# A two-layer transformer tower: attention, a transposed shared FFN and the routed experts in one block

## What was changed

Attention, shared FFN and routed stage become functions that return one body for each engine, and a single block calls them one after the other; their buffers are carved out of one arena, in which the experts' weights lie over attention's buffers. Their load waits for attention's last logits. The shared FFN is turned round: 4 groups of 512 tokens, hidden rows in 5 chunks of 128 and one of 64 (done in two halves of the tokens), so that gate and up come out with hidden on the partitions and the down products read them without a transpose. Gate and up of the first four chunks, and the gate of a fifth, are placed among attention's last tiles. Rows are scattered ahead of the tags. The first product of the last layer's weights stays in the routed stage, the second one goes to the final stage. There, image 0 is summed on VectorE, image 1 on GpSimd after image 0's normalization, the power of 0.5 is replaced by a product, and images 1 to 3 are loaded inside the stage.

```diff
+def gate_order(pe):                # gathered here from attention's tensor(pe, sh), k is its iteration
+    k == NT - 1:  gate(0), up(0) after out_project(k - 1); gate(1) after router(k - 2); up(1) after weights_of_values(k)
+    k == NT:      gate(2) after values(k - 1); up(2) after x2_transpose(k - 2); gate(3), up(3) after router(k - 2)
+    k == NT + 1:  gate(4) after x2_transpose(k - 2)
 # ScalarE: silu(0) and silu(1) in iteration NT, silu(2) and silu(3) in NT + 1
 # VectorE: product(0), (1), (2) in iteration NT, product(3) in NT + 1
...
+    def pair(n):
+        return 1 if n < LEAD else n % 2
+    def products(n, out, first):
+        g, j = chunk(n)                                  # 6 chunks a group, GT = 4 tiles a group
+        for c in range(KD):
+            cols = slice(first + j * P, min(first + (j + 1) * P, first + HS))
+            if j < FULL:
+                last = nc.tensor.matmul(out, ws12[:, c, cols], x2T_all[:, GT * g:GT * (g + 1), c, :],
+                                        start=c == 0, stop=c == KD - 1)
+            else:
+                for a in range(2):
+                    t = GT * g + a * GT // 2
+                    last = nc.tensor.matmul(out[REST * a:REST * (a + 1), :], ws12[:, c, cols],
+                                            x2T_all[:, t:t + GT // 2, c, :], start=c == 0, stop=c == KD - 1)
+        return last
+    def down(pe, g, half):
...
+        for a, i in enumerate((half, half + GT // 2)):
+            for j in range(FULL):
+                nc.tensor.matmul(pY[a], hT[:, (g * (FULL + 1) + j) % RING, i * P:(i + 1) * P], ws3[:, j, :],
+                                 start=j == 0, stop=False)
+        for a in range(2):
+            rows = slice(REST * a, REST * (a + 1))
+            last = nc.tensor.matmul(pY[a], hT[rows, (g * (FULL + 1) + FULL) % RING, half * P:(half + 1) * P],
+                                    ws3[rows, FULL, :], start=False, stop=True)
+    def tensor(pe):
+        up(pe, LEAD)
+        for n in range(LEAD + 1, UN):
+            g, j = chunk(n)
+            gate(pe, n)
+            up(pe, n)
+            if n == LEAD + 1:
+                count_slots(pe)
+            if g > 0 and j < 2:
+                down(pe, g - 1, j)
+    def weights(sp):
+        sp.wait_ge(att["lg_ok"], NT)
+        sp.dma_start(keep["w12"], io["w12"]).then_inc(keep["w_in"], 16)
...
 # routed stage, TensorE
+        sh.down(pe, G - 1, 0)
         pe.wait_ge(keep["w_in"], 32)
...
-            run(pe, step)
+        step(-2, 0, -1)
+        sh.down(pe, G - 1, 1)
+        run(pe, step, -1)
...
 # final stage, VectorE
+            def first_sums():
+                dve.wait_ge(h_in[0], 48)
+                v.tensor_tensor(ysum[:], yin[:, 0, 0], yin[:, 0, 1], ALU.add).then_inc(s["ys_ok"], 1)
+                dve.wait_ge(s["ys_ok"], 1)
+                v.tensor_tensor(hs[:, 0], hin[:, 0], ysum[:], ALU.add).then_inc(s["hs_ok"], 1)
```

More of the change, by code:

```diff
@@ L3 @@
 from concourse import mybir
+from collections import namedtuple
 from contextlib import ExitStack
@@ L33 @@
 HK = [P, P, HE - 2 * P]
+HS = 2 * HE
+FULL = HS // P
+REST = HS - FULL * P
+G = 4
+GT = NT // G
+GN = GT * P
+HALF = GN // 2
+UN = G * (FULL + 1)
+LEAD = 4
+ARENA = 22000
+RING = 8
 TOP = 2
@@ L56, in has, with __init__, __call__ @@
     return not isinstance(k, int) or lo <= k < hi
+SimpleStage = namedtuple("SimpleStage", "sync tensor scalar gpsimd vector")
+SharedStage = namedtuple("SharedStage", "weights store gate up down tensor silu scalar product vector gpsimd")
+class Carver:
+    def __init__(self, arena, at=0):
+        self.arena, self.at = arena, at
+    def __call__(self, name, shape):
+        size = math.prod(shape[1:])
+        part = self.arena[:, self.at:self.at + size]
+        self.at += size
+        assert self.at <= ARENA, name
+        axes = [f"a{n}" for n in range(len(shape) - 1)]
+        if len(axes) == 1:
+            return part
+        return part.rearrange(f"p ({' '.join(axes)}) -> p {' '.join(axes)}", **dict(zip(axes, shape[1:])))
@@ new lines, in gated_unit_buffers @@
+def gated_unit_buffers(nc, ctx, sb, ps):
+    u = {
+        "xT": sb("xT", [P, 2, KD, P]), "sil": sb("sil", [P, 2, HE]), "h": sb("h", [P, 2, HE]),
+        "hT": sb("hT", [P, KH, P]),
+        "gate": [ps[:, 512:512 + HE], ps[:, 2560:2560 + HE]], "up": [ps[:, 1024:1024 + HE], ps[:, 1536:1536 + HE]],
+        "pHT": ps[:, 2048:2048 + KH * P], "y": [ps[:, 0:D], ps[:, 3072:3072 + D]],
+        "pXT": ps[:, 3584:3584 + KD * P],
+    }
+    for n in "gate_mm up_mm h_tr y_mm xT_ok sil_ok h_ok hT_ok y_ok".split():
+        u[n] = ctx.enter_context(nc.semaphore("ro_" + n))
+    return u
@@ new lines, in tensor_gate, with tensor_up @@
+def tensor_gate(nc, pe, u, n, par, w):
+    ge(pe, u["xT_ok"], n + 1)
+    ge(pe, u["sil_ok"], n - 1)
+    for c in range(KD):
+        last = nc.tensor.matmul(u["gate"][par], u["xT"][:, par, c, :], w(c)[0], start=c == 0, stop=c == KD - 1)
+    last.then_inc(u["gate_mm"], 1)
+def tensor_up(nc, pe, u, n, par, w):
+    ge(pe, u["h_ok"], n - 1)
+    for c in range(KD):
+        last = nc.tensor.matmul(u["up"][par], u["xT"][:, par, c, :], w(c)[1], start=c == 0, stop=c == KD - 1)
+    last.then_inc(u["up_mm"], 1)
@@ new lines, in tensor_transpose_h, with tensor_down @@
+def tensor_transpose_h(nc, pe, u, n, par, ident):
+    ge(pe, u["h_ok"], n + 1)
+    ge(pe, u["hT_ok"], n)
+    for c in range(KH):
+        last = nc.tensor.transpose(u["pHT"][0:HK[c], c * P:(c + 1) * P], u["h"][:, par, c * P:c * P + HK[c]], ident[:])
+    last.then_inc(u["h_tr"], 1)
+def tensor_down(nc, pe, u, n, par, w3):
+    ge(pe, u["hT_ok"], n + 1)
+    ge(pe, u["y_ok"], n - 1)
+    for c in range(KH):
+        last = nc.tensor.matmul(u["y"][par], u["hT"][0:HK[c], c, :], w3(c), start=c == 0, stop=c == KH - 1)
+    last.then_inc(u["y_mm"], 1)
@@ L215, in scores @@
[L215 to L240, removed]
@@ L256, in values @@
[L256 to L295, removed]
@@ L297, in cw_logits @@
[L297 to L303, removed]
-                else:
-                    ge(pe, s["cwT_mm"], 2 * t + 1)
-                for j in (2 * part, 2 * part + 1, 2 * part + 4, 2 * part + 5):
-                    rows = rows_of(j)
-                    last = mm(Y[:, at(j):at(j) + P], qc[rows, j, :], kT[rows, j // 4, :], start=True, stop=True)
-                last.then_inc(s["cwT_mm"], 1)
@@ L599, in _, with o_transpose @@
-        @block.vector
-        def _(dve):
-            v = nc.vector
-            dve.wait_ge(e_in, 16)
-            dve.wait_ge(c_ok, 3)
+            else:
+                ge(pe, s["cwT_mm"], 2 * t + 1)
+            for j in (2 * part, 2 * part + 1, 2 * part + 4, 2 * part + 5):
+                rows = rows_of(j)
+                last = mm(Y[:, at(j):at(j) + P], qc[rows, j, :], kT[rows, j // 4, :], start=True, stop=True)
+            last.then_inc(s["cwT_mm"], 1)
+        def o_transpose(t):
+            ge(pe, s["on_ok"], t + 1)
+            ge(pe, s["ln_ok"], min(t + 2, NT))
+            if t == NT - 1:
+                ge(pe, s["wT_ok"], NT)
+            for c in range(KD):
+                last = tr(pOT[:, c * P:(c + 1) * P], on[:, :, :].rearrange("p h d -> p (h d)")[:, c * P:(c + 1) * P],
+                          ident[:])
+            last.then_inc(s["o_tr"], 1)
@@ new lines, in router, with tok @@
+        def router(t):
+            ge(pe, s["x2T_ok"], t + 1)
+            ge(pe, s["h0_ok"], min(t + 5, NT))
+            for c in range(KD):
+                last = mm(pLg, x2T_all[:, t, c, :], wg[:, c, :], start=c == 0, stop=c == KD - 1)
+            last.then_inc(s["lg_mm"], 1)
+        def tok(t):
+            ge(pe, s["x2T_ok"], t - 3)
+            if t == 1:
+                ge(pe, s["h0_ok"], 1)
+            if t == 2:
+                ge(pe, s["h0_ok"], 2)
+            if t == 3:
+                ge(pe, s["h0_ok"], 3)
+            if t == 0:
+                pe.wait_ge(tok_in, 32)
+            ge(pe, x_in[t % 2], (t // 2 + 1) * 16)
+            for c in range(KF):
+                last = mm(pTok, xt[0:FK[c], t % 2, c, :], wtok[0:FK[c], c, :], start=c == 0, stop=c == KF - 1)
+            last.then_inc(s["tok_mm"], 1)
@@ new lines, in out_project, with w_transpose @@
+        def out_project(t):
+            ge(pe, s["oT_ok"], t + 1)
+            ge(pe, s["cwd_ok"], min(t + 3, NT))
+            if t == NT - 2:
+                ge(pe, s["sc_ok"], NT)
+            if t == NT - 1:
+                ge(pe, s["h2_ok"], NT - 1)
+            for c in range(KD):
+                last = mm(pY, oT[:, c, :], wo[:, c, :], start=c == 0, stop=c == KD - 1)
+            last.then_inc(s["y_mm"], 1)
+        def w_transpose(t):
+            ge(pe, s["w_ok"], t + 1)
+            ge(pe, s["qkm_ok"], min(t + 2, NT))
+            if t == NT - 1:
+                ge(pe, s["ln_ok"], NT)
+                ge(pe, s["oT_ok"], NT - 1)
+            for j in range(HP):
+                last = tr(X[:, j * P:(j + 1) * P], w[:, j, :], ident[:])
```

(261 more changed lines are left out.)

1392 lines of the change are left out of this document (596 added, 796 removed).

## What the kernel has to compute

```python
def reference(x, ...):                      # x: (8, 5, 128, 128), 8 images, 256 tokens each, D = 256
    h = tokens(x)                           # patchify, einsum, layernorm, gamma
    h = h + attention(layernorm(h))         # 16 heads, 64 compressed slots, sequences of 8 images
    h = h + ffn0(layernorm(h))
    h = h + attention1(layernorm(h))        # per image: cosine similarities, softmax, weighted sum + x
    h = h + tanh(ln(h) @ weight @ aux1 @ aux2 + bias)
    return h

def ffn0(xf):                               # 2048 tokens, 8 experts of hidden 352, top 2, shared hidden 704
    top_logits, idx = top_k(xf @ Wg, 2)
    w = zeros(n, 8).at[arange(n), idx].add(softmax(top_logits))
    h = silu(einsum('tc,ech->eth', xf, W1)) * einsum('tc,ech->eth', xf, W2)
    y = einsum('eth,ehc,te->tc', h, W3, w)
    hs = silu(xf @ Ws1) * (xf @ Ws2)
    return y + hs @ Ws3
```

## The kernel as it stood

| what | before |
|---|---|
| median time | 704.28 us |
| profiled execution: time, span | 712.23 us, 710.4 us |
| mean granted TensorE clock | 0.963 |
| busy: PE, VectorE, ScalarE, GpSimd | 648.2, 349.9, 294.3, 222.6 us |
| HBM traffic | 67 GB/s over the span |

### Profiler output for the unedited kernel

How to read it: one execution, slowest core, us unless ns; L and a number is a source line. 1 busy time by engine, 2 the same in 40 slices (tenths; PEclk the granted TensorE clock), 3 DMA queues, 4 the chain that set the end, 5 groups by cost and what they waited for, 6 DMA issues and landing times. The chain is left out here.

```text
span 710.4 us, 17390 instructions
## 1 busy us (share of the span) xinstructions
PE 648.2 (91%) x6429; PEld 490.0 (69%) x6430; DVE 349.9 (49%) x729; ACT 294.3 (41%) x701; POOL 222.6 (31%) x268
## 2 busy tenths in 40 slices
PE   2989899999999999669999999699999999937997
PEld 1657677777777777556777777477777777726885
DVE  2257688888788888536222222122222222218964
ACT  1235555655665665324323232133232232204774
POOL 0023123222222223200777750022222222248931
PEclk9999999999999999959999999899999999987999
DMA  5202800000000000009302430111212111354012
GB/s 173 74 20 73 288 24 23 14 14 13 14 14 13 14 2 3 2 25 405 142 16 60 127 103 15 41 58 59 66 59 66 60 59 66 103 177 135 6 41 75
DMA packets 32446, 48.74 MB, mean 69 GB/s; under 512 B 5328, under 2 KB 28432, under 8 KB 32000
## 3 DMA queue, kind: packets, MB, share of 16 engines
q1 hardware_dynamic: 27136, 37.63, 16.0%
q0 software_dynamic: 4528, 9.39, 4.0%
q10 hardware_dynamic: 720, 0.86, 0.4%
HBM read 29.21 MB, written 18.68 MB: 67 GB/s over the span
## 5 line engine op out<-in xcount | busy, mean ns | idle before, releaser
L1119 POOL DMA_INDIRECT ys<-yo,row_of x39 | 37.4, 958 | 166.9 <-DVE yo L1193 165.3
L571 POOL TENSOR_TENSOR w<-ex,rn 128x1024 f32<-128x1024 f32 x16 | 37.7, 2356 | 109.7 <-ACT ex L500 109.7
L819 DVE TENSOR_TENSOR ro_h<-ro_sil,ps 128x352 f32<-128x352 f32 x39 | 20.3, 521 | 93.3 <-PE ps L779 93.3
L565 POOL TENSOR_TENSOR r<-ve,mhalf 128x1 f32<-128x1 f32 x48 | 26.3, 547 | 121.5 <-DVE ve L625 121.5
L796 PE MATMUL ps<-w_all,ro_hT 128*128 (+1 forms) x234 | 57.2, 380 | 0.7 <-ACT ro_hT L810 0.7
L771 PE MATMUL ps<-w_all,ro_xT 128*128 x156 | 54.6, 473 | 1.1 <-ACT ro_xT L1176 1.1
L779 PE MATMUL ps<-w_all,ro_xT 128*128 x156 | 53.1, 463 | 0.0
L803 ACT ACTIVATE ro_sil<-ps 128x352 f32<-128x352 f32 x39 | 18.1, 463 | 82.9 <-PE ps L771 82.9
L803 ACT ACTIVATE sh_sil<-ps 128x352 f32<-128x352 f32 x32 | 14.8, 463 | 85.5 <-PE ps L771 85.5
L819 DVE TENSOR_TENSOR sh_h<-sh_sil,ps 128x352 f32<-128x352 f32 x32 | 16.7, 521 | 63.6 <-PE ps L779 63.5
L796 PE MATMUL ps<-ws_all,sh_hT 128*128 128x256 f32 (+1 forms) x192 | 46.8, 380 | 0.6 <-ACT sh_hT L810 0.6
(11 more groups left out here) (195 smaller groups left out, 1413.8 us busy)
## 6 DMA issues: line engine op xcount, KB each, us to landing
w_all<-in_w SPq DMA_DIRECT2D x1, 5632.0 KB, 16.9
xs<-zeros_all SPq DMA_DIRECT2D x1, 4992.0 KB, 18.2
xr<-xs SPq DMA_DIRECT2D x39, 128.0 KB, 2.0
yin<-ys SPq DMA_DIRECT2D x16, 256.0 KB, 3.2
xt<-in_x SPq DMA_DIRECT2D x16, 192.0 KB, 2.3
w_all<-in_w SPq DMA_DIRECT2D x1, 3072.0 KB, 23.8
hb<-h_all SPq DMA_DIRECT2D x16, 128.0 KB, 2.6
hin<-hb SPq DMA_DIRECT2D x8, 256.0 KB, 4.0
```

The lines of the kernel that those rows point to most:

```text
L565: nc.gpsimd.tensor_tensor(r[:], ve[:], mhalf[:], ALU.pow).then_inc(s[f"r{n}_ok"], 1)
L571: nc.gpsimd.tensor_tensor(w[:, :, :].rearrange("p j c -> p (j c)"), ex[:], rn[:], ALU.mult)\
L819: nc.vector.tensor_tensor(u["h"][:, par, :], u["sil"][:, par, :], u["up"][par], ALU.mult).then_inc(u["h_ok"], 1)
L1119: nc.gpsimd.indirect_dma_start(out=keep["ys"], out_offset=bass.IndirectOffsetOnAxis(ap=row_of[:, k:k + 1], axis=0), in_=yo[:, k % 2, :], i ...
```

## Forecast, written ahead of the run

TensorE was taken to bound the shared stage and hardly anywhere beside it. Terms 3 + 15 + 2 + 2.5 + 6 + 4.5 = 33 us, plus some 4 for barriers: 704.3 - 37 = 667 us, 8 in 10 between 658 and 676.

## Measured

The edit saved 3.9% of the run time.

The changed kernel takes 677.65 us (median of four runs, 676.56 to 685.08) against 704.86 us (median of four) for the kernel before: ratio 0.9611, 95% interval 0.9553 to 0.967. That is 27.2 us less, where 37 were forecast, and 1.65 us above the end of the range. One thing is needed to read the two traces side by side: in some runs TensorE works at half rate for most of the first 50 us and everything behind starts some 7 us later, and the profiled execution of before (712.23 us against a median of 704.86) is such a run, that of after is not.

A forecast was written before the change was run, and what follows sets the result against it.

The forecast's parts named there:

- handover: Between shared and routed stage: rows loaded ahead and a down product fill TensorE's wait, so about 6 us go.
- the final stage's head: Start of the final stage: image 0 summed faster on VectorE, less contention, fewer power columns; 4 to 5 us gained.
- an allowance of 4 us for barriers: At stage starts: barriers and waits that the profile's slices blur, some 4 us gained.
- the chain at attention's end: Attention's last chain: denser TensorE holds its clock, worth some 5 us, inserted pieces give back 3; 2 us net.
- The new form of the products: Shared stage: 147456 columns at 0.845 ns, about 125 us against 128, so some 3 us gained.
- pieces moved, with the stage's ramp: Attention's end: nine pieces of 1.7 us, most of 15 us free; shared stage's ramp goes too, 2 to 3 us.
- The strongest case on the other side: Attention's end: inserted pieces wait on ScalarE and VectorE; tail, routing, weight load slip some 40 us: 708 us; slower 0.02.

## Afterwards

### Why the prediction was right in direction and short in range

The forecast was 667 us, 37 us less; measured were 677.65 us, 27.2 us less. The main cause of the gain is TensorE work moved to where TensorE was idle. Nine gate and up pieces of the shared FFN sit among attention's last steps: with these pieces alone taken out, the kernel takes 693.14 us, 15.5 us more. Second is the filled handover: with the first rows of the routed stage loaded only behind the last store, and no product to fill the wait, it takes 685.99 us, 8.3 more. Third are the two 64-wide halves of the last chunk of hidden rows that run side by side on the array, 8.7 us of the trace; the padding and the waits of the new form spend some 2 to 4 us of it again. With all three undone the kernel takes 710.58 us, 4.4 more than the 706.20 of the kernel before beside it.

The forecast failed mainly at three terms: the final stage's head (4.5 us forecast, a loss of 1.4 measured), an allowance of 4 us for barriers, of which at most 0.3 was found, and the chain at attention's end (2 us forecast, a loss of 1.3). The new form of the products made up a part, with 6.8 us where 3 were forecast, so the total is nearer to the forecast than its terms are.

Point by point, in us gained. The measured column goes by stretches of the traces: the last chain of attention runs from the last weighing of scores to the last logits, the shared stretch from there to the first gate of the routed stage, and the routed one from there to the first product of the last layer's weights. It sums to the 26.0 us by which the traces differ from the last weighing on; the new form is what is left when the rest of the shared stretch is taken off:

| step of the prediction | forecast | measured | from |
|---|---|---|---|
| pieces moved, with the stage's ramp | 17.5 | 15.0 | shared stretch 125.44 without them, 110.40 with them |
| attention's last chain | 2 | -1.3 | 19.59 before, 20.85 after |
| new form of the products | 3 | 6.8 | by subtraction: the shared stretch lost 27.3; less 15.0 and 5.5 |
| handover | 6 | 6.9 | 5.5 in the shared stretch, 1.4 in the routed one |
| final stage's head | 4.5 | -1.4 | 86.09 before, 87.53 after |
| barriers and waits blurred by the slices | 4 | 0 | none found apart; 0.3 at one barrier is within the rows above |

- **The pieces are nearly free: right.** They are 15.4 us of TensorE work (nine at 1.71); without them the shared stretch is 15.0 us longer, and attention's last chain only 1.25 us shorter.
- **A denser TensorE shortens attention's last chain by a net 2 us: wrong.** The granted clock did rise from 0.50 to 1.00, but the chain grew from 19.59 to 20.85 us. The pieces come first in TensorE's order and delay it by more than the clock gives back: with the pieces taken out the clock is at 0.50 again and the chain takes 19.60 us. The last transpose of x2 is an example: VectorE has the rows ready at 306.91 us (306.50 and 0.41), and the transpose starts at 308.22 behind a gate, as the timeline of the changed kernel shows:

```profile
306.50 0.41 DVE L770 TENSOR_SCALAR x<-h_all,arena_all 128x256 f32<-128x256 f32 x1 [0.66 <-POOL arena_all L689]
...
308.22 0.38 PE L377 MATMUL ps<-ident,x 128*128 128x128 f32 x2
```

- **The new form brings 3 us: the term was mis-sized, by two errors that partly cancel.** It counted every column at 0.845 ns and so missed that the halves of the last chunk run side by side (16 pieces in 1.95 us; as 8 pieces of double width, one after the other, 3.65), worth 8.7 us. It also took TensorE as never waiting there, while it waits 6.2 us: 3.8 for an addition on VectorE that stands behind a product, 1.9 for the routing, 0.5 for the last product. Where VectorE adds first, the kernel takes 673.42 us, 4.2 less, so the waits for the addition are paid in full; the other two were not removed alone. The wait for the routing is gone also where the halves are one product, so the 8.7 us are net of it: 3 + 8.7 - 4.3 = 7.4 us, against 6.8 by subtraction.
- **The handover gives about 6 us: right in mechanism.** The traces show 6.9, and the kernel with the handover undone takes 8.3 us more: TensorE waits 4.18 us for the rows, and the work behind the wait runs at a granted clock of 0.52.
- **The final stage's head gives 4.5 us: wrong, and with 5.9 us the largest miss.** The step that failed was to follow the first image alone and take its lead for the stage's. Image 0 was faster as forecast: its normalization is done 5.5 us after the stage's first work, against 9.3. But the change makes GpSimd begin image 1's sums only behind it, at 603.70 us, so VectorE waits 2.96 us for these sums and TensorE then 4.10 for image 1's rows. Behind that gap TensorE is at half rate (granted clock 0.53 from 612 to 616 us): before, the dot products of image 0 ran at half rate and those of image 1 at full rate, after it is the other way round. The timeline before, dot products of images 0 and 1:

```profile
643.47 3.73 PE L1276 MATMUL ps<-x3T 128*128 128x256 f32 x8
...
649.42 1.97 PE L1276 MATMUL ps<-x3T 128*128 128x256 f32 x8 [1.34 <-DVE sim L1496]
```

and after, with the two waits in between:

```profile
605.26 2.04 PE L1376 MATMUL ps<-x3T 128*128 128x256 f32 x8
606.35 0.75 DVE L1587 BATCH_NORM_STATS2 st<-hs 128x6 f32<-128x256 f32 x2 [2.96 <-POOL hs L1523]
611.39 0.66 PE L1355 MATMUL ps<-ident,x 128*128 128x128 f32 x4 [4.10 <-DVE x L1609]
...
614.16 3.75 PE L1376 MATMUL ps<-x3T 128*128 128x256 f32 x8 [1.50 <-DVE sim L1619]
```

  Image 3's normalization begins 24.5 us after the stage's first work, against 24.7. With the whole final stage of before put back the kernel takes 677.75 us, the same, and the stretch to the end 87.85 us against 87.53, so the new head is worth 0.3 us. The loss of 1.4 comes from a later start: 8.80 us pass from the last scatter's issue to the stage's first work (589.13 to 597.93), against 7.08 before (625.27 to 632.35). This is not due to the loads: with all four images loaded ahead, as before, it is 8.79 us. What holds the end of the longer block was not settled.
- **Four microseconds for barriers: wrong.** This term rested on no row. Between attention and the shared stage the kernel before passes its barrier in 0.3 us, from the end of the last logits at 318.30 us to the copy at 318.58; between the shared and the routed stage, the kernel without the barrier but with the old order waits 4.18 us for the rows, where the kernel before waited 4.02.

The strongest case on the other side, that the pieces delay the tail, the routing and the weights by more than all the gain, had the right mechanism at 1.3 us instead of 40: attention's last chain grew by that, but the last of the rows was handed to its scatter at 363.56 us, and TensorE never waited for them or for the weights.

### What to carry to other kernels

Look for work that can go where the bounding engine idles, and fill a known wait with work that is already due: these two moves made most of the gain. The new layout of the products gained, as far as these runs show, by its halves side by side: without them, and without the two moves, the kernel was slower than before (710.58 against 706.20 us). Price a stage's head by the image or tile at which the bounding engine becomes full, not by the first one: here the first image came early and the engine then waited longer for the second. After a reorder, list the waits of the bounding engine once more: exchanging two instructions of an engine with slack was worth another 4.2 us. Before two traces are compared, align them at a common instruction, since 8.7 of the 34.7 us between these two were not the change's.

### What the runs showed that was not expected

TensorE can work at half rate for some 30 us at a kernel's start while the granted clock in the profile's stretches reads 1.00 for most of that time. The same four pieces of attention's first tile take 2.07 us in one run and 1.13 in the other. The timeline of the kernel before, with eight like pieces of the first and of the second tile:

```profile
19.05 1.92 PE L231 MATMUL ps<-x1T,wq 128*128 128x128 f32 x8
...
23.34 2.07 PE L253 MATMUL ps<-wv,x1T 128*128 128x256 f32 x4
...
46.06 1.16 PE L231 MATMUL ps<-x1T,wq 128*128 128x128 f32 x8
```

The timeline after:

```profile
22.94 1.13 PE L355 MATMUL ps<-arena_all 128*128 128x256 f32 x4
```

The slices from 16 to 40 us stand at 1.00 before (0.86 and 0.72 in the two behind), and those from 16 to 32 us after, so at a kernel's start the rate has to be read from durations. The kernel with the single product for 64 rows, whose profiled execution has it too (2.08 us for the four pieces), reaches the last weighing at 296.94 us where the changed kernel does at 289.85. What decides when the full rate comes was not studied.

The chunk with 64 hidden rows, which looks like waste by padding, costs half of what its columns say. Here products on the two halves of the array overlapped, issued in turn, two pieces for the one half and two for the other (no other order was run): 16 pieces of 256 columns took 1.95 us, where 20 pieces of the same width over the full array took 4.58, and with one product of double width in their place the shared stretch was 8.7 us longer.
